# Attention with the mask, the V copy and the lengths of q and k moved between engines

## What was changed

The mask is kept in fp32 and added by VectorE as it moves the scores from PSUM to P; its maximum, negated, is then the bias of the exponential, so the separate subtraction goes. The mask matmuls of TensorE go; for the very first tile of a layer it writes the one block that no product covers. TensorE waits for the free scores' buffer ahead of the last transposition of P, two tiles earlier in the count. V is copied from PSUM by VectorE instead of ScalarE. Both q and k are scaled to unit length by GpSimd. The inverse lengths come from ScalarE's logarithm and an exponential with scale -0.5; GpSimd splits the sum of squares in two factors within bounds before, and multiplies the two results behind. GpSimd's step has another order (bounds, normalise t+1, rotation t+5, unit t+4), and its loop is unrolled.

```diff
@@ -167,14 +164,17 @@
         t1 = [fsb(f"t1_{k}", [128, 2, INNER]) for k in range(2)]
         t2 = [fsb(f"t2_{k}", [128, 2, INNER]) for k in range(2)]
         qk_sq = fsb("qk_sq", [128, 2, INNER])
-        ss = fsb("ss", [128, 2 * HEADS, 2])
-        floored = [fsb(f"floored{k}", [128, 2 * HEADS]) for k in range(2)]
-        rn = [fsb(f"rn{k}", [128, 2 * HEADS]) for k in range(XB)]
+        ss = [fsb(f"ss{k}", [128, 2 * HEADS]) for k in range(2)]
+        raised = fsb("raised", [128, 2 * HEADS])
+        bounded = [fsb(f"bounded{k}", [128, 2, 2 * HEADS]) for k in range(2)]
+        logs = fsb("logs", [128, 2, 2 * HEADS])
+        factors = [fsb(f"factors{k}", [128, 2, 2 * HEADS]) for k in range(2)]
+        rn = fsb("rn", [128, 2 * HEADS])
         qk = [fsb(f"qk{k}", [128, 2, INNER]) for k in range(XB)]
         qkT = [fsb(f"qkT{k}", [128, 2, HP, 128]) for k in range(2)]
         V = [fsb(f"V{k}", [128, INNER]) for k in range(XB)]
         Vm = [fsb(f"Vm{k}", [128, INNER]) for k in range(2)]
-        mx = fsb("mx", [128, HEADS])
+        less = [fsb(f"less{k}", [128, HEADS]) for k in range(2)]
         psums = [fsb(f"psums{k}", [128, HEADS]) for k in range(2)]
         rs = [fsb(f"rs{k}", [128, HEADS]) for k in range(2)]
         P = [fsb(f"P{k}", [128, HEADS, 128]) for k in range(XB)]
...
@@ -221,8 +221,9 @@
 
 
         ATT_PER_LAYER = {n: TILES for n in """
-            qk_made v_made rotation_parts squared squares_summed sums_floored inverse_length qk_rotated k_unit qk_turned qkT_copied
-            scores maxima less_max exps sums_inverse p_normalised p_turned pT_copied v_copied mixed o_copied""".split()}
+            qk_made v_made rotation_parts squared squares_summed sums_raised sums_bounded length_logs
+            length_factors inverse_length qk_rotated qk_unit qk_turned qkT_copied
+            scores masked maxima exps sums_inverse p_normalised p_turned pT_copied v_copied mixed o_copied""".split()}
         ATT_PER_LAYER |= {n: PAIRS for n in "projected x_updated".split()}
         LN_PER_STAGE = {n: PAIRS for n in "mean centred squared variance log_variance rstd normalised".split()}
         vm_built = [sem(f"vm_built{k}") for k in range(2)]
...
@@ -324,7 +325,7 @@
             (bo[:], a["L0_attn_bo"]),
         ]
         LOADED = 16 * len(load_list)
-        ffn_list = [(maskf, a["c_mask"]), (rot_c[:], a["c_rot_c"]), (rot_s[:], a["c_rot_s"])]
+        ffn_list = [(maskf[:], a["c_mask"]), (rot_c[:], a["c_rot_c"]), (rot_s[:], a["c_rot_s"])]
         for l in range(DEPTH):
             f = F[l]
             ffn_list += [
...
@@ -710,29 +711,30 @@
                                                      qk[j][:, c, 128 * hp:128 * hp + 128], ident[:])
                     mm.then_inc(A["qk_turned"], 1)
 
+                def scores_free(t):
+                    pe.wait_ge(A["qkT_copied"], A0["qkT_copied"] + t + 1)
+                    if not below(t, 1):
+                        pe.wait_ge(A["masked"], A0["masked"] + t)
+
                 def sims(n, j):
 
                     t, pos = XB * n + j, j % 2
-                    pe.wait_ge(A["qkT_copied"], A0["qkT_copied"] + t + 1)
                     cur, prev = qkT[j % 2], qkT[(j + 1) % 2]
-                    if not below(t, 1):
-                        pe.wait_ge(A["less_max"], A0["less_max"] + t)
-                    for par in range(2):
-                        nc.tensor.matmul(pS[:, par, :, :].rearrange("p h k -> p (h k)"), identb[:],
-                                         maskb[:, pos, :, :].rearrange("p h k -> p (h k)"), start=True, stop=False,
-                                         skip_group_check=True)
+                    if below(t, 2):
+                        scores_free(t)
                     for hp in range(HP):
                         for par in range(2):
                             r = slice(64 * par, 64 * par + 64)
                             nc.tensor.matmul(pS[0:64, par, hp, 0:64], cur[r, 0, hp, 0:64], cur[r, 1, hp, 0:64],
-                                             start=False, stop=True, skip_group_check=True)
+                                             start=True, stop=True)
                             mm = nc.tensor.matmul(pS[64:128, par, hp, :], cur[r, 0, hp, 64:128], cur[r, 1, hp, :],
-                                                  start=False, stop=True, skip_group_check=True)
-                        if pos:
+                                                  start=True, stop=True)
+                        if pos or below(t, 1):
+                            keys = prev if pos else cur
                             for par in range(2):
                                 r = slice(64 * par, 64 * par + 64)
-                                mm = nc.tensor.matmul(pS[0:64, par, hp, 64:128], cur[r, 0, hp, 0:64], prev[r, 1, hp, 64:128],
-                                                      start=False, stop=True, skip_group_check=True)
+                                mm = nc.tensor.matmul(pS[0:64, par, hp, 64:128], cur[r, 0, hp, 0:64], keys[r, 1, hp, 64:128],
+                                                      start=True, stop=True)
                     mm.then_inc(A["scores"], 1)
 
                 def turn_p(n, j):
...
@@ -744,6 +746,8 @@
                         pe.wait_ge(A["pT_copied"], A0["pT_copied"] + t)
                     for par in range(2):
                         for hp in range(HP):
+                            if par * HP + hp == HEADS - 1 and not (isinstance(t, int) and t + 2 >= TILES):
+                                scores_free(t + 2)
                             mm = nc.tensor.transpose(pT[:, par, 128 * hp:128 * hp + 128], P[j][:, par * HP + hp, :], ident[:])
                     mm.then_inc(A["p_turned"], 1)
 
...
@@ -791,7 +795,7 @@
                         if at(i):
                             turn_p(i, j)
                         if isinstance(i, int) and i == PAIRS - 1 and j == XB - 1:
-                            pe.wait_ge(A["less_max"], A0["less_max"] + TILES)
+                            pe.wait_ge(A["masked"], A0["masked"] + TILES)
                             up(l, 0, 1)
                         n, k = tile_at(i, j, 2)
                         if at(n):
...
@@ -1080,6 +1084,14 @@
                         act.wait_ge(A["squares_summed"], A0["squares_summed"] + t)
                     nc.scalar.activation(qk_sq[:], pA[:], ACT.Square).then_inc(A["squared"], 1)
 
+                def lengths(t, k):
+                    act.wait_ge(A["sums_bounded"], A0["sums_bounded"] + t + 1)
+                    nc.scalar.activation(logs[:], bounded[k % 2][:], ACT.Ln).then_inc(A["length_logs"], 1)
+                    act.wait_ge(A["length_logs"], A0["length_logs"] + t + 1)
+                    if not below(t, 2):
+                        act.wait_ge(A["inverse_length"], A0["inverse_length"] + t - 1)
+                    nc.scalar.activation(factors[k % 2][:], logs[:], ACT.Exp, scale=-0.5).then_inc(A["length_factors"], 1)
+
                 def qk_copy(t, j):
                     act.wait_ge(A["qk_turned"], A0["qk_turned"] + t + 1)
                     nc.scalar.copy(qkT[j % 2][:].rearrange("p c h k -> p (c h k)"), pT[:].rearrange("p c n -> p (c n)")
...
@@ -1090,22 +1102,14 @@
                     nc.scalar.copy(PT[:].rearrange("p h k -> p (h k)"), pT[:].rearrange("p c n -> p (c n)")
                         ).then_inc(A["pT_copied"], 1)
 
-                def v_copy(n, j):
-
-                    act.wait_ge(A["v_made"], A0["v_made"] + XB * n + j + 1)
-                    if not (l == 0 and below(n, 1)):
-                        act.wait_ge(vm_built[j // 2], 32 * (PAIRS * l + n))
-                    nc.scalar.copy(V[j][:], pV[:]).then_inc(A["v_copied"], 1)
-
                 def exps(t, j):
-                    act.wait_ge(A["less_max"], A0["less_max"] + t + 1)
-                    act.wait_ge(A["inverse_length"], A0["inverse_length"] + t + 1)
+                    act.wait_ge(A["maxima"], A0["maxima"] + t + 1)
                     if not below(t, 2):
                         act.wait_ge(A["sums_inverse"], A0["sums_inverse"] + t - 1)
                     for par in range(2):
                         for hp in range(HP):
-                            h, a = 2 * hp + par, par * HP + hp
-                            mm = nc.scalar.activation(P[j][:, a, :], P[j][:, a, :], ACT.Exp, scale=rn[j][:, h:h + 1],
+                            a = par * HP + hp
+                            mm = nc.scalar.activation(P[j][:, a, :], P[j][:, a, :], ACT.Exp, bias=less[j % 2][:, a:a + 1],
                                                       accum_out=psums[j % 2][:, a:a + 1])
                     mm.then_inc(A["exps"], 1)
 
...
@@ -1121,14 +1125,14 @@
                             p_copy(t)
                         if j == 2 and at(i - 1):
                             norm_square(l, i - 1)
-                        n4, k4 = tile_at(i, j, 4)
+                        n, k = tile_at(i, j, 4)
+                        if at(n):
```

(103 more changed lines are left out.)

## The program it belongs to

```python
DIM, DEPTH, HEADS, DIM_HEAD, WINDOW, INNER = 128, 2, 8, 64, 64, 512

def l2norm(t):
    return t / jnp.clip(jnp.linalg.norm(t, axis=-1, keepdims=True), 1e-12)
...
def _layer(x, wqkv, qs, ksc, wo, lg, lb, w1, b1, w2, b2):
    h = shift_token(x)                       # half the channels come from the token before
    q, k, v = jnp.split(h @ wqkv, 3, axis=-1)
    ...
    q = l2norm(q) * qs
    k = l2norm(k) * ksc
    q, k = rotary_xpos(q, k)                 # also scales q and k with the position
    # windows of 64 tokens; each sees itself and the window before; q times 8
    sim = jnp.einsum('bhwid,bhwjd->bhwij', bq, bk)
    mask = (i < j) | (i > j + WINDOW) | (j == -1)
    sim = jnp.where(mask, -jnp.finfo(sim.dtype).max, sim)
    attn = jax.nn.softmax(sim, axis=-1)
    o = jnp.einsum('bhwij,bhwjd->bhwid', attn, bv)
    x = x + o @ wo
    ...                                      # layer norm and gated feed-forward
```

## Where the time went without the edit

| | before |
|---|---|
| median of 3 executions | 1232.02 us (1230.98 to 1232.39) |
| profiled execution, its own time | 1232.75 us |
| span of the profiled execution | 1231.0 us |
| PE busy | 1128.8 us (92%) |
| PEld busy | 628.6 us (51%) |
| VectorE busy | 932.5 us (76%) |
| ScalarE busy | 903.4 us (73%) |
| GpSimd busy | 952.6 us (77%) |
| granted TensorE clock, mean | 0.971 |

### Its profile

The page is one execution under the profiler, slowest core; times in us unless marked ns, Lnnn a source line. Parts: engine busy times, 40 slices in busy tenths (PEclk is TensorE's granted clock), DMA queues, the critical chain, the costliest instruction groups (busy, mean ns, idle before and its releaser), DMA issues. The chain is left out here.

```text
span 1231.0 us, 23191 instructions
## 1 busy us (share of the span) xinstructions
PE 1128.8 (92%) x8019; PEld 628.6 (51%) x8110; DVE 932.5 (76%) x982; ACT 903.4 (73%) x2164; POOL 952.6 (77%) x507
## 2 busy tenths in 40 slices
PE   5899999999999785899999997997899999997995
PEld 2444545545454432566666665332556666665442
DVE  3799999999999983878878884345778888775255
ACT  1988898898988831778888887422678888888443
POOL 1799999999999972999999995001999999996601
PEclk8899999999999896999999999998999999999998
DMA  5431412213132103111100100000111101100002
GB/s 177 145 104 44 145 52 94 103 43 126 54 104 86 52 0 79 29 26 25 26 21 19 26 21 10 9 0 2 27 27 25 26 17 24 26 21 10 1 1 68
DMA packets 41722, 58.27 MB, mean 47 GB/s; under 512 B 7386, under 2 KB 28612, under 8 KB 41668
## 3 DMA queue, kind: packets, MB, share of 16 engines
q1 hardware_dynamic: 41668, 57.57, 15.7%
HBM read 40.51 MB, written 2.36 MB: 35 GB/s over the span
## 5 line engine op out<-in xcount | busy, mean ns | idle before, releaser
L1230 DVE TENSOR_TENSOR_SCAN hb<-dA,pB 128x1024 f32<-128x1024 f32 x128 | 290.6, 2282 | 11.8 <-PE pB L530 6.5
L1557 POOL TENSOR_TENSOR hb<-hb,csb 128x1024 f32<-128x1024 f32 x104 | 244.2, 2362 | 16.0 <-DVE hb L1230 15.9
L1590 POOL TENSOR_TENSOR qk<-t 128x1024 f32<-128x1024 f32 x64 | 151.4, 2365 | 115.0 <-DVE t L1353 115.0
L549 PE MATMUL pY<-hb,ident 128*128 128x512 f32 x464 | 222.0, 597 | 4.2 <-POOL hb L1555 4.1
L1108 ACT ACTIVATE P<-P,rn 128x128 f32<-128x128 f32 x512 | 198.0, 391 | 0.0
L1597 POOL TENSOR_TENSOR rn<-floored,minus_half 128x16 f32<-128x16 f32 x64 | 190.6, 2978 | 0.0
L935 ACT ACTIVATE dA<-delta,nA 128x510 f32<-128x510 f32 x256 | 164.3, 708 | 24.0 <-DVE hb L1230 20.7
L1610 POOL TENSOR_TENSOR P<-P,rs 128x1024 f32<-128x1024 f32 x64 | 121.4, 1897 | 32.1 <-DVE rs L1380 32.1
L685 PE MATMUL pA<-wqkv,hT 128*128 128x512 f32 x256 | 128.0, 624 | 18.4 <-ACT qk_sq L1081 11.9
L549 PEld LDWEIGHTS pY<-hb,ident 128*128 128x128 f32 x464 | 84.5, 191 | 82.5 <-issue 69.8
L1350 DVE TENSOR_TENSOR t<-pA,tc 128x1024 f32<-128x1024 f32 x64 | 78.1, 1221 | 50.2 <-PE pA L685 50.1
(11 more groups left out here) (167 smaller groups left out, 2472.5 us busy)
## 6 DMA issues: line engine op xcount, KB each, us to landing
csb<-c_rows SPq DMA_DIRECT2D x64, 512.0 KB, 3.8
Vm<-V SPq DMA_DIRECT2D x64, 128.0 KB, 2.3
hT<-xT SPq DMA_DIRECT2D x64, 64.0 KB, 1.8
xin<-in_L_attn_x SPq DMA_DIRECT2D x8, 256.0 KB, 4.3
x0T<-xT SPq DMA_DIRECT2D x2, 1024.0 KB, 11.5
out<-rows SPq DMA_DIRECT2D x8, 256.0 KB, 3.6
wqkv<-in_L_ffn_wqkv SPq DMA_DIRECT2D x2, 768.0 KB
w1f<-in_L_ffn_w SPq DMA_DIRECT2D x2, 341.0 KB
```

The costliest lines, as they stand in the source:

```text
L549: mm = nc.tensor.matmul(pY[:, q // NG, :], ident[:], hb[HB[q]][:, k, :], start=False, stop=(q % NG == NG - 1 and k == states - 1), skip_gr ...
L1230: nc.vector.tensor_tensor_scan(hb[HB[q]][:].rearrange("p k t -> p (k t)"), dA[q % NDA][:].rearrange("p k s t -> p (k s t)"), pB[:, q % 2]. ...
L1557: nc.gpsimd.tensor_tensor(state[:], state[:], csb[:, q % NG], ALU.mult).then_inc(hc_done, 1)
L1590: nc.gpsimd.tensor_tensor(qk[j][:], t1[j % 2][:], t2[j % 2][:], ALU.add).then_inc(A["qk_rotated"], 1)
```

## A guess before measuring

TensorE and GpSimd were taken to share the attention's limit, with TensorE alone setting the pace after the change. 0.37 us a tile over 64 tiles is 24 us, so 1232 less 24 gives about 1208 us, 1190 to 1230 in 8 of 10 cases.

## Timing with the edit

The edit saved 1.5% of the run time.

The median of four executions is 1214.09 us (1212.8 to 1214.7) against 1232.2 us (1230.98 to 1232.54) before: a ratio of 0.9853, 95% interval 0.9836 to 0.987. The change takes about 18 us away, 1.5%. The profiled execution after took 1212.8 us; the spans of the two profiled executions are 1231.0 and 1211.0 us, 20 us apart.

The account below looks back on a forecast made before the run.

Parts of the forecast that it names:

- Step 1: Attention stage: TensorE and GpSimd share the limit, busy 273.46 and 267.77 of 290 us in the later stretch.
- Step 2: Attention tiles: TensorE loses the two mask matmuls, 0.37 us a tile, 24 us over 64 tiles.
- Step 3: GpSimd's tile falls from 8.3 to about 7.2 us, so GpSimd stops sharing the limit.
- few us more: Attention: a few us more may return, as TensorE waited now and then for the unit keys.
- Step 4: Attention: ScalarE about even; VectorE about 0.4 us more a tile, from 74% to about 79% busy, not limiting.
- Step 5: Before P's last transposition: no stall from the earlier scores' buffer wait, as one VectorE pass instead of two frees it.
- the longer hand-over of the lengths: In each ramp: a little time is lost to the hand-over GpSimd, ScalarE, GpSimd; no size given.
- The other side: Small GpSimd operations cost 0.5 us each, ScalarE waits behind; GpSimd's tile grows to 8.7 us, about 1257 us; slower 0.13.

## Review

### Why the prediction was right in its number, and which of its steps failed

The forecast was 1208 us within 1190 to 1230, and faster; 1214.09 was measured. That the whole came near is in part luck, because two errors of opposite sign nearly met: the mask matmuls gave about 10 us less than the 24 us put down for them, and GpSimd's shorter tile gave about 6.5 us that were not in the sum.

**The main cause.** Two things made the kernel faster. TensorE sets the pace of the attention's steady loop (tiles 4 to 24 of the 32 of a layer), and the two bf16 matmuls that added the mask were 0.43 us of its tile; without them four tiles of the loop fell from 34.46 to 33.53 us, and tiles 4 to 31 of the two layers give 13.4 of the 20 us between the profiled spans. The first four tiles of each layer give 7.4 us together: about 0.9 of them are the mask matmuls again, the other 6.5 come with GpSimd's shorter tile (with its power alone replaced by a product in the kernel before, these tiles gave 7.4 us; what GpSimd's new order adds is not separated). On the way to the first mix 1.5 us go back. Put back alone in the changed kernel, such matmuls brought the loop back to 103.40 us for twelve tiles (103.39 before) and the kernel to 1225.91 us. Taken out of the kernel before, with only the wait for the scores' buffer moved as well, the kernel took 1218.13 us instead of 1232.43.

**Step 1: TensorE and GpSimd share the limit inside the attention.** Half wrong. GpSimd was busy 98.63 of 103.39 us in the loop, but in the kernel before with its power replaced by a product it fell to 65.29 us and the loop stayed at 103.40. It followed TensorE; it did not hold it. It did set the pace in the first tiles, 8.2 us each before: in the same run tiles 0 to 4 of each layer fell from 36.3 to 32.6 us. A stretch average and a busy share near one could not tell these apart; the starts of one instruction, tile by tile, did.

**Step 2: TensorE loses 0.37 us a tile, over 64 tiles 24 us.** This is the term that was mis-sized. The work removed was more, 0.43 us: the profile's row of matmuls has one mask matmul a tile where the code issues two, since its records are partly missing (12 in twelve tiles, with 24 weight loads of the same line), and its 379 ns are the length of one in the pipeline, not its share of time. But only 13.4 us came, in tiles 4 to 31, where 0.43 us times 54 tiles would be 23. The rest went into two waits of TensorE for ScalarE, 0.54 and 0.32 us in every four tiles. The first is in the shortest tile. After the change a loop between two engines sets that tile at 7.5 us: ScalarE copies P's transpose, TensorE mixes and turns q and k, ScalarE copies those, does eight exponentials, and copies the next P. ScalarE's timeline after shows that round:

```profile
586.28 0.99 ACT L1102 COPY PT<-pT 128x1024 f32<-128x1024 f32 x1
...
588.72 0.59 ACT L1118 COPY oT<-pE 128x512 f32<-128x512 f32 x1
589.74 1.01 ACT L1097 COPY qkT<-pT 128x1024 f32<-128x1024 f32 x1 [0.44 <-PE pT L710]
590.65 0.40 ACT L1112 ACTIVATE P<-P,less 128x128 f32<-128x128 f32 x1
...
593.74 0.99 ACT L1102 COPY PT<-pT 128x1024 f32<-128x1024 f32 x1
```

It is 7.46 us from copy to copy, and within it ScalarE waits 0.44 us for TensorE. The second wait is in the third tile of the four, ahead of V, for ScalarE's logarithm of the variance, which stands right behind eight exponentials and ends at 602.10 us, while V starts at 602.25:

```profile
601.43 0.67 ACT L1070 ACTIVATE lr<-pV,eps 128x512 f32<-128x512 f32 x1
```

The test was the changed kernel with four exponentials of two heads each in place of eight, in the same order. Both waits were gone, four tiles took 32.6 us, and the kernel 1197.84 us, 16 less than the changed kernel (5.0 of them lie in tiles 24 to 31, where the same exponentials bring 6.6 us to the kernel before as well). The starts of the mixes on TensorE show it tile by tile, in us:

| kernel | the four tiles of the loop |
|---|---|
| before | 7.49, 8.10, 8.18, 10.70 |
| after | 7.49, 7.67, 8.10, 10.27 |
| before, four wide exponentials | 7.32, 8.12, 8.17, 10.70 |
| after, four wide exponentials | 6.89, 7.69, 7.74, 10.27 |

The change took 0.43 us from two of the four tiles, nothing from the shortest and 0.08 from the third. With the wide exponentials in both kernels it takes 0.43 us from every one. In the shortest tile before, TensorE's own 7.32 us, with the mask in them, were already a little less than the 7.5 of ScalarE's round, and when the mask went, that round stayed. ScalarE's busy share (87 of 101 us) looked harmless: an engine can have idle time and still be in the loop that sets the pace.

**Step 3: GpSimd falls to about 7.2 us a tile.** It fell to 7.62. The scaling of q and k cost 1.90 as estimated, but the five small operations, put down at 0.2 us each, start 0.30 to 0.33 us apart and take 1.46 us of the tile. Nothing hung on it in the loop. The "few us more" were expected from TensorE's waits for the unit keys and stood in no sum; what GpSimd's shorter tile brought is about 6.5 us, and in the first tiles.

**Step 4: ScalarE about even, VectorE fuller but not limiting.** Right. VectorE went from 74% to 78% of the later stretch (226.79 of 290 us), its V copy takes 0.68 us where ScalarE's took 0.59. The kernel before without mask matmuls, with V still on ScalarE and the power still on GpSimd, has the same loop to 0.01 us, so these moves together did nothing to it; and with the shorter exponentials the loop fell to 97.8 us while VectorE's busy time stayed (88.37 and 88.05 us). ScalarE's busy time in the loop went from 88.75 us in 103.39 to 87.34 in 100.59.

**Step 5: no stall from the earlier wait for the scores' buffer.** Right: the scores start 0.96 to 0.97 us behind the first transposition of P in every tile of the loop. The way to the first mix is longer by 1.3 and 0.2 us in the two layers. The prediction expected a little there from the longer hand-over of the lengths; no run separates that from GpSimd's new order.

**The other side,** GpSimd's small operations at 0.5 us and ScalarE standing behind them, did not come: the logarithm waited 5.2 us in 24 tiles for GpSimd's bounds. It was right to look at ScalarE's order, but the wait that mattered was TensorE's for ScalarE.

### What to carry to other kernels

When work is taken off the engine that sets the pace of a software pipeline, the gain is bounded by the next loop between engines, tile by tile: add up the copies, products and exponentials that must follow one another from one tile to the next, and hold that against the shortest tile, not against the mean. Starts of one instruction that runs once per tile split a small difference into fill, loop and drain, and each may have another limiter. Here the kernel without GpSimd's power was 11 us faster, which fits neither that GpSimd sets the pace of the loop nor that it does not matter; by the starts the loop had gained nothing and the first four tiles of each layer 7.4 us. Reordering one engine to shorten a loop can close a longer one, so a test of such a loop should shorten an operation and keep the order.

### What the runs showed of the hardware

GpSimd's power on 128x16 values took 2.9 us in the kernel before, a product in its place 0.22 us (205 to 233 ns): the cost is the function, not the start of an instruction.

A small operation of GpSimd can take longer beside one of VectorE. The timeline after has GpSimd's product of 128x16 at 0.76 us instead of its median of 0.224:

```profile
607.32 0.76 POOL L1618 TENSOR_TENSOR rn<-factors 128x16 f32<-128x16 f32 x1
```

VectorE's operation at that time, with two inputs from SBUF (lc and lr), which ended at 608.00:

```profile
607.25 0.75 DVE L1336 SCALAR_TENSOR_TENSOR hn<-lc,lg,lr 128x512 f32 x1 [0.81 <-ACT lr L1075]
```

By the Trainium skill, "GPSIMD Engine Reference", section "1. Specifications", GpSimd shares its SBUF interfaces with VectorE and meets contention with instructions of VectorE that have two SBUF inputs; the trace agrees. It is not one case: of the 64 such products after, ten took 0.67 to 0.77 us and the rest at most 0.24, and of the 64 powers before, ten took 3.35 to 3.37 us and the rest at most 2.93; all twenty slow ones start while this operation of VectorE runs, and none of the others does. No run here changed that operation, so the link is read from the overlap alone. The other passes of VectorE in the loop have at most one large input in SBUF, and GpSimd's normalising pass beside them stays within 1894 to 1902 ns in all 64 tiles of the kernel before.
